# Attention steps of a fused transformer block: the second maxima tile is issued ahead of head 2's scores

**Profiler page.** One profiled execution on the slowest core, in us unless ns is written; L12 is line 12 of the kernel. 1 busy time (PEld: TensorE's weight loads), 2 busy tenths in 40 slices (PEclk: granted clock), 3 DMA queues, 4 the chain that ended last, 5 costly groups with the idle time before them and its releaser, 6 DMA issues.

```text
span 1438.0 us, 23597 instructions
## 1 busy us (share of the span) xinstructions
PE 1379.5 (96%) x6983; PEld 860.2 (60%) x6983; DVE 999.9 (70%) x1598; ACT 781.5 (54%) x1423; POOL 1029.3 (72%) x496
## 2 busy tenths in 40 slices
PE   6997999989999999999999999999899989999995
PEld 5786888864455545455545554555454358888884
DVE  5543444686777777777777777777675968888784
ACT  4212222105677767777777777777577744444442
POOL 0513433105899989999999999999799148888873
PEclk9998999998999999999999999999999999999998
DMA  8677775638387678777768776876767124444531
GB/s 316 230 192 255 241 254 207 182 141 189 86 182 163 146 173 174 161 156 176 168 156 186 163 159 155 191 161 153 159 151 175 40 75 135 128 124 134 122 103 38
DMA packets 129757, 233.55 MB, mean 162 GB/s; under 512 B 16476, under 2 KB 67348, under 8 KB 122004
## 3 DMA queue, kind: packets, MB, share of 16 engines
q1 hardware_dynamic: 121048, 169.83, 42.0%
q0 software_dynamic: 8640, 62.92, 21.6%
HBM read 109.93 MB, written 59.27 MB: 118 GB/s over the span
## 4 chain that ended last, share of the span: by engine, by line
PE 65%; DVE 3%; DMA 3%; issue 2%; SPq 1%; ACT 1%; POOL 1%; DVEq 0%; ACTq 0%; POOLq 0%
PE a_s L1248 17%; PE a_o L1260 15%; PE m_pm L733 14%; PE a_s L77 9%; PE a_o L77 4%; PE m_pm L77 3%; PE a_s L1284 2%; DMA a_acc_p<-a_probs 2%; DVE a_acc_p L1200 2%; DMA den_d<-a_den 1%; SPq L838 1%; ACT a_probs L1151 1%; DVE m_nmax L748 1%; PE m_pm L1773 1%; DMA s_rec<-rec_d 0%
## 5 line engine op out<-in xcount | busy, mean ns | idle before, releaser
L748 DVE TENSOR_REDUCE m_nmax<-m_pm 128x1 f32<-128x1024 f32 x512 | 602.6, 1217 | 190.8 <-PE m_pm L733 188.6
L1151 ACT ACTIVATE a_probs<-a_s 128x512 f32<-128x512 f32 x960 | 524.6, 598 | 200.1 <-PE a_s L1248 179.0
L1248 PE MATMUL a_s<-m_q,m_k 98*128 98x512 f32 x960 | 370.1, 427 | 9.9 <-ACT a_probs L1151 5.7
L1248 PEld LDWEIGHTS a_s<-m_q,m_k 98*128 98x128 f32 x960 | 181.9, 190 | 248.3 <-ACT a_probs L1151 182.2
L733 PE MATMUL m_pm<-m_k,m_q 96*128 96x512 f32 x1024 | 326.7, 401 | 2.8 <-DVE m_nmax L748 2.7
L1066 POOL TENSOR_TENSOR a_acc_b<-a_acc_b,a_probs 128x2048 f32<-128x2048 f32 x60 | 283.2, 4720 | 4.2 <-ACT a_probs L1151 1.4
L1260 PE MATMUL a_o<-a_probs,a_vs 128*32 128x512 f32 x2048 | 276.0, 611 | 4.2 <-ACT a_probs L1151 4.1
L733 PEld LDWEIGHTS m_pm<-m_k,m_q 96*128 96x128 f32 x1024 | 192.5, 191 | 44.3 <-DVE m_nmax L748 7.0
L1066 POOL TENSOR_TENSOR a_acc_p<-a_probs 128x2048 f32<-128x2048 f32 x30 | 138.6, 4621 | 103.1 <-ACT a_probs L1151 103.1
L1066 POOL TENSOR_TENSOR a_acc_b<-a_probs 128x2048 f32<-128x2048 f32 x30 | 146.3, 4876 | 3.9 <-ACT a_probs L1151 3.4
L1066 POOL TENSOR_TENSOR a_acc_p<-a_acc_p,a_acc_b 128x2048 f32<-128x2048 f32 x30 | 139.3, 4644 | 8.9 <-DMA a_acc_p<-a_probs 8.8
(11 more groups left out here) (145 smaller groups left out, 1949.5 us busy)
## 6 DMA issues: line engine op xcount, KB each, us to landing
a_acc_p<-a_probs POOLq DMA_DIRECT2D x60, 1024.0 KB, 8.8
qk_hi<-q_o_hi SPq DMA_DIRECT2D x64, 256.0 KB, 2.7
qk_lo<-q_o_lo SPq DMA_DIRECT2D x64, 256.0 KB, 2.9
m_q<-qk_hi SPq DMA_DIRECT2D x32, 512.0 KB, 6.5
m_k<-qk_hi SPq DMA_DIRECT2D x32, 512.0 KB, 10.7
v_d<-q_o_v SPq DMA_DIRECT2D x32, 256.0 KB, 2.3
m_q<-qk_lo SPq DMA_DIRECT2D x16, 512.0 KB, 8.8
m_k<-qk_lo SPq DMA_DIRECT2D x16, 512.0 KB, 5.0
```

The costliest lines, as they stand in the source:

```text
L748: self.nc.vector.tensor_reduce(self.nmax[:, r, m:m + 1], self.pm[:, m % 2], AX.X, ALU.max, negate=True).then_inc(self.taken[m % 2], 1)
L1151: nc.scalar.activation(probs[:, (ESTEPS * r + s) % SLOTS, h], score_bank(u, s, h), ACT.Exp, scale=SCALE).then_inc(s_taken, 1)
L1248: nc.tensor.matmul(score_bank(u, s, h), mx.k[r][0:STACK, h, kt * P:(kt + 1) * P], mx.q[r][0:STACK, h, half * QH:(half + 1) * QH], start=Tr ...
```

**Old kernel.**

| what | value |
|---|---|
| median of 3 runs | 1442.27 us (1435.93 to 1443.34) |
| the profiled execution's own time | 1439.83 us |
| its span in the profile | 1438.0 us |
| TensorE matmul busy | 1379.5 us (96%) |
| GpSimd busy | 1029.3 us (72%) |
| VectorE busy | 999.9 us (70%) |
| ScalarE busy | 781.5 us (54%) |
| granted TensorE clock, mean | 0.983 of full speed |
| TensorE idle ahead of the maxima matmuls, ended by VectorE | 2.7 us |

**Task.**

```python
# x: 4 sequences of 1024 rows of 512, float32; 16 heads of 32
q, k, v = (split_head(layernorm(x) @ W.T + b) for W, b in ((Wq, bq), (Wk, bk), (Wv, bv)))
scores = jnp.einsum('bhqd,bhkd->bhqk', q, k) / 32 ** 0.5
probs  = jax.nn.softmax(scores, axis=-1)
out    = jnp.einsum('bhqk,bhkd->bhqd', probs, v)
x = x + layernorm(merge_heads(out) @ Wo.T + bo)
# ... then x + layernorm(ffn(layernorm(x))): a dense layer and top-2 of 8 LoRA experts
```

**Modification.** The call for the scores of head 2 moves behind the second maxima tile (`maxima(late)`) and behind the one transpose in step 12, so that the scores of heads 2 and 3 stand next to each other. Nothing is added or taken away.

```diff
@@ in unit(u, r, turn) of the TensorE program, for each step s @@
                         sums(u - 1, (r - 1) % RING, 1)
                     if s == SUM0 and not is_last(u):
                         sums(u, r, 0)
-                    next_scores(2)
                     if s == ROWS and exists(u + 1):
                         mx.transpose_rows(pe, u + 1, (r + 1) % RING, ident)
                     maxima(late)
+                    next_scores(2)
                     next_scores(3)
                     if is_last(u):
                         weighted(u, r, turn, s)
```

**Outcome.** The edit cost 1.2% of the run time.

| | before | after |
|---|---|---|
| median | 1442.80 us (4 runs, 1435.93 to 1443.34) | 1457.72 us (4 runs, 1457.03 to 1458.60) |
| the profiled execution's own time | 1439.83 us | 1458.02 us |
| its span | 1438.0 us | 1456.2 us |

The changed kernel takes 1.0121 times as long, 95% interval 1.0102 to 1.014: about 15 us slower. The forecast was 1456 us.

The account below looks back on a forecast made before the run. TensorE was taken to bound the attention steps at 3.07 us; after the change a 3.12 us loop through ScalarE's exponentials, plus 0.02 for filling, costs 0.07 over 225 steps, 16 us put at 14: 1456 us, range 1442 to 1470.

Parts of the forecast that it names:

- TensorE bounds the steps before: Attention steps before the change: TensorE waited 0.9 us in all from 500 to 1000 us, steps repeating every 3.07 us.
- the loop at 3.12 us: Product to product after the change: 1.56 to head 2's scores, 0.44, 0.48, 0.60 and 0.04, against 3.07 before.
- a product that starts from a wait and loses time in filling: Weighted product on TensorE: starting from a wait may lose a little more, estimated 0.02 us a step.
- the hand-over from the last exponential to the product: From the end of head 3's exponential on ScalarE to TensorE's weighted product: estimated 0.04 us.
- some 225 steps of 0.07 us: Attention steps with a late tile, 15 units of 16 less the first unit's uneven steps: 16 us, put at 14.
- The strongest way to no loss: Exponentials hide ahead of the product, even maxima tiles remove TensorE's 2.7 us VectorE waits: 1439 us; within 0.5% given 0.24.

**Why the prediction was right.**

The main cause: the change made the kernel 15 us slower because head 2's scores now start 1.56 us after each weighted product in place of 0.99, and the chain that hangs on them (exponential of head 2, exponential of head 3, next product) closes a loop of 3.14 us, where TensorE's own work of a step is 3.07. With head 3's exponential alone cut to half its columns and the order of the change kept, the steps took 3.08 us and the kernel 1441.0 us, 1.0005 times the kernel before: the loop through that exponential is the loss.

- **The forecast held that TensorE bounds the steps before, with head 3's exponential done 0.23 us ahead of the product.** Held. With head 2's scores moved back by only one maxima matmul, 0.35 us in place of 0.57, head 3's exponential still ended 0.22 us ahead of the product, steps stayed at 3.05 to 3.08 us and the kernel took 1444.4 us, ratio 1.0011. TensorE's own work of a step in the new order is 3.07 to 3.08 us, as the run with the shortened exponential shows.
- **It put the loop at 3.12 us, plus an estimated 0.02 us for a product that starts from a wait and loses time in filling.** The sum of 3.14 was right, but no run shows a loss in filling: the first matmul behind the product starts 1.00 us after it, against 0.99 before. The exponentials take 1.08 us from the start of one to the end of the other, as the forecast had it; what was short in the 3.12 us is the hand-over from the last exponential to the product, 0.06 us and not 0.04.
- **It counted some 225 steps of 0.07 us, 16 us, and put them at 14 without a reason.** The total was met (1456 forecast, 1457.7 measured), but in part by luck: terms that the sum left out nearly cancel. Some 205 steps got longer, by 0.07 to 0.08 us in the ordinary ones. Left out on the slow side: where the product also waits for its output bank or for v, the sequencer's instructions for these waits stand behind the wait for the exponential, and since that one comes late, they are paid in the open, 0.08 and 0.19 us, 3.2 us in 12 units. With them put ahead of it, these steps fell from 3.22 and 3.33 us to 3.14 and the kernel took 1454.4 us. Left out on the fast side: the first unit, whose steps have up to three maxima tiles, got 2.6 us shorter, and the step with the transpose 0.12 us in each regular unit; why was not tested.
- **The strongest way to no loss was that evenly spaced maxima tiles take away TensorE's 2.7 us of waits for VectorE.** It happened, down to 0.3 us, and was too small against 15 us.

One later step of reasoning failed, in an experiment: that head 3's part of the product starts 0.75 us after its first. Its four heads start within 0.04 us, so a separate wait for head 3 gained 0.02 us a step and left the kernel at 1451.6 us. The same split wait in the order before cost nothing (1441.96 us, ratio 1.0009).

The loss does not show as idle time: TensorE reads 96% busy in both kernels, and its waits for the exponential ahead of the product sum to 1.6 us from 500 to 1000 us, where the longer steps cost some 12 us (9.6 units of 1.25). By the Trainium skill, page "Perfetto Trace Analysis", section "Summary: the profiler window per engine type", the end of a TensorE record is an estimate. The traces agree: a score matmul is drawn 0.40 us long where the next one starts 0.23 us after it, so its record can cover a wait of 0.07 us behind it.

The kernel before also had a few longer steps, about 3 us in all in the profiled execution. The longest, 4.69 us (the 12th of unit 3), holds the only 0.9 us that TensorE is seen to wait from 500 to 1000 us: an exponential had waited 2.4 us for an accumulating DMA, by this line of the waits from 525 to 533 us:

```profile
ACT a_probs L1151 <- DMA a_acc_p<-a_probs: 2.4, 1, 2.4
```

What stays open: the cause of the other longer steps, and whether the kernel before has more of them than the changed one, whose profiled execution shows few.

**What to carry to other kernels.**

An engine that is never idle can still have a loop through another engine just under its own period: add up the loop, from the start of the consumer over the moved producer and back, before moving work ahead of the producer; here head 2's exponential started 0.47 us later (2.00 us behind the product in place of 1.53), the loop had 0.40 us of room (3.07 less 1.53 + 1.08 + 0.06), and the missing 0.07 us was paid in each of some 205 steps. Measure the period between two like instructions and not idle records, for a busy record can cover a wait. Inside a loop whose counter the waits depend on, put waits that are met early ahead of the one that is met last, so that no instruction of the sequencer stands between the late wait and the work.

**What the runs showed of the hardware.**

- **A late wait is cheapest on the weight load itself.** In the changed kernel's loop the wait for the exponential stood on a register instruction where other waits followed: with one such instruction the step was 0.08 us longer, with two 0.19. With the met waits put ahead, the weight load carried the late wait and the step was an ordinary one. In the three units outside the loop, putting them ahead moved the late wait onto an EVENT_SEMAPHORE instruction 0.11 us ahead of the product, and cost 0.09 us. The page "Perfetto Trace Analysis" of the Trainium skill, section "Identifying Dependency Chains", says that instructions that wait for several engines may have EventSemaphore instructions ahead of them with further wait conditions; the trace agrees in these three units, and in the loop the register instructions carried the waits.
- **Where its input is ready, an exponential starts 0.48 us after the one ahead of it, but its record lasts 0.60.** So two overlap. Four of them (128 x 512) are drawn as 2.28 us in the kernel before, where head 3's input came late (0.10 us of it idle), and as 2.07 in the changed one; this is why ScalarE's busy time fell from 781.5 to 759.7 us for the same work. On half of the columns the two took 0.87 us in place of 1.08.
- **Changing between the full-width matmuls and the four narrow ones of the product costs TensorE about 0.1 us each way.** The first matmul behind the product is followed after 0.34 us, others after 0.23, whether it is a score or a maxima matmul; the product comes 0.33 to 0.34 us after the matmul ahead of it where it does not wait.
